# A quarter of layer 1's edge groups gathered from a table in SBUF

**Profile.** The page is one execution under the profiler, slowest core; times in us unless marked ns, Lnnn a source line. Parts: engine busy times, 40 slices in busy tenths (PEclk is TensorE's granted clock), DMA queues, the critical chain, the costliest instruction groups (busy, mean ns, idle before and its releaser), DMA issues. The chain is left out here.

```text
span 6326.3 us, 102706 instructions
## 1 busy us (share of the span) xinstructions
PE 4031.7 (64%) x15875; PEld 2923.5 (46%) x15876; DVE 3944.8 (62%) x9139; ACT 2577.2 (41%) x7541; POOL 3613.1 (57%) x3499
## 2 busy tenths in 40 slices
PE   0344117888888888669866666666666666349991
PEld 0232114555555555558645444454445444236660
DVE  7999986777777777634485555555555555553337
ACT  6555332222222222324345555555555555513331
POOL 3334436777777777442227777777777777362220
PEclk9755558999999999779886787766876677559995
DMA  3000003333333334334454444444444444353335
GB/s 95 8 17 17 0 8 103 108 108 107 108 108 106 106 105 107 98 105 114 110 149 114 114 114 114 114 114 114 114 112 114 114 113 114 101 193 88 91 94 176
DMA packets 377417, 633.80 MB, mean 100 GB/s; under 512 B 86020, under 2 KB 265656, under 8 KB 376984
## 3 DMA queue, kind: packets, MB, share of 16 engines
q0 software_dynamic: 160272, 441.47, 23.9%
q1 hardware_dynamic: 200088, 169.98, 10.9%
q10 hardware_dynamic: 16976, 21.50, 1.0%
HBM read 544.63 MB, written 90.93 MB: 100 GB/s over the span
## 5 line engine op out<-in xcount | busy, mean ns | idle before, releaser
L2239 POOL DMA_INDIRECT g_rows<-table,g_place x1664 | 1652.1, 993 | 537.6 <-issue 404.3
L2388 PE MATMUL ps<-g_rows,g_spot 128*128 128x258 f32 x3328 | 1234.1, 550 | 777.5 <-ACT g_rows L2349 773.0
L1001 POOL DMA_INDIRECT b_rows<-table,b_place x1248 | 1201.5, 963 | 418.4 <-issue 337.7
L2388 PEld LDWEIGHTS ps<-g_rows,g_spot 128*128 128x128 f32 x3328 | 930.0, 288 | 1015.3 <-issue 806.8
L2307 DVE TENSOR_TENSOR acc<-acc,ps 128x258 f32 x1664 | 704.9, 424 | 643.6 <-PE ps L2388 537.3
L1131 PE MATMUL ps<-b_rows,b_spot 128*128 128x256 f32 x3328 | 965.7, 403 | 220.4 <-DVE X L1036 214.4
L2349 ACT ACTIVATE g_rows<-g_rows,g_e 128x129 f32<-128x129 f32 x3328 | 994.9, 388 | 0.1
L1036 DVE TENSOR_TENSOR X<-X,ps 128x256 f32 x1664 | 700.2, 421 | 460.2 <-PE ps L1131 269.8
L1131 PEld LDWEIGHTS ps<-b_rows,b_spot 128*128 128x128 f32 x3328 | 539.2, 189 | 630.1 <-issue 590.2
L1819 PE MATMUL ps<-m_W,e_hT 128*128 x2616 | 766.3, 423 | 7.0 <-DVE e_z L1758 6.2
L555 POOL TENSOR_TENSOR mark<-keys 128x832 f32<-128x832 f32 (+2 forms) x130 | 340.3, 2618 | 572.9 <-DVE keys L637 572.9
(11 more groups left out here) (294 smaller groups left out, 5039.9 us busy)
## 6 DMA issues: line engine op xcount, KB each, us to landing
e_xb<-dram_sent SPq DMA_DIRECT2D x218, 129.0 KB, 2.0
g_src_rows<-sorted_src SPq DMA_DIRECT2D x208, 128.0 KB
g_rows<-table,g_place POOLq DMA_INDIRECT x1664
c_yr<-dram_back SPq DMA_DIRECT2D x98, 256.0 KB, 3.1
b_rows<-table,b_place POOLq DMA_INDIRECT x1248
m_W<-in_L_ffn_w_dram ACTq DMA_DIRECT2D x2, 8192.0 KB, 41.6
e_last_b<-in_L_ffn_b_dram SPq DMA_DIRECT2D x114, 128.0 KB, 4.6
e_last_b<-in_L_ffn_expert_b_dram SPq DMA_DIRECT2D x104, 128.0 KB, 4.3
```

The costliest lines, as they stand in the source:

```text
L1001: nc.gpsimd.indirect_dma_start(rows[:, far_n[j], k, :], None, dram["table0"][:, :], bass.IndirectOffsetOnAxis(place[:, j, k:k + 1], 0)).th ...
L2239: nc.gpsimd.indirect_dma_start(rows[:, q, k, :], None, dram["table1"][:, :], bass.IndirectOffsetOnAxis(place[:, q, k:k + 1], 0)).then_inc( ...
L2388: nc.tensor.matmul(bank[k % MAINS][:, 0:2 * HW], spot[:, q, k, :], rows[:, q, k, 0:2 * HW], start=True, stop=True).then_inc(summed, 1)
```

**Old kernel.**

| | us |
|---|---|
| time, median of 3 (range) | 6333.24 (6330.19 to 6334.39) |
| the profiled execution, its span | 6328.18, 6326.3 |
| layer 1's gathers, first and last start | 3259.3 to 5447.6 |
| TensorE, VectorE, ScalarE, GpSimd busy over the span | 4031.7, 3944.8, 2577.2, 3613.1 |
| VectorE busy in 3200 to 3220 us (combination), of 20 us | 19.75, at 201 GB/s of DMA |
| ScalarE busy in 5480 to 5500 us (`finish_heads`), of 20 us | 19.77, at 0 GB/s of DMA |

**Computes.**

```python
def head(Wh, bh, ah):
    h = x @ Wh.T + bh
    s_src = h @ ah[:D]
    s_dst = h @ ah[D:]
    score = s_src[src] + s_dst[dst]
    lrelu = jnp.where(score > 0, score, ALPHA * score)
    e = jnp.exp(-lrelu)
    row_sum = jax.ops.segment_sum(e, src, num_segments=n)
    num = jax.ops.segment_sum(e[:, None] * h[dst], src, num_segments=n)
    h_prime = num / row_sum[:, None]
    return jax.nn.elu(h_prime)
x = x + _L1_gnn_ref(_layernorm(x, axis=-1), edge_index, L1_gnn_W, L1_gnn_b, L1_gnn_a, 6250)
```

**Change tried.** Layer 1's projected rows are kept in SBUF too (`T1`, 50 x 262 floats per partition). To make room, the 49 tiles of X are stored to memory (`home`) during the combination, the space of X serves as the gather's row and one-hot buffers, and `finish_heads` loads X back. Four octs are in flight instead of two, and a round is four octs: one near, whose rows come from `T1` by two one-hot products per group into two PSUM banks and one copy per pair by ScalarE, and three far, gathered by GpSimd as before. VectorE builds the one-hot matrix group by group between the additions instead of eight in one instruction, and computes the next oct's scores after the fourth addition's place rather than between the octs.

```diff
 def gather_heads
-        OCT, RING = 8, 2
-        ROUNDS = SLOTC // (OCT * RING)
+        OCT, RING = 8, 4
+        FAR_OCTS = RING - 1
+        RATE_AT = 4
+        FIND_AFTER, COPY_AFTER = (0, 4, 8, 12), (4, 8, 12, 16)
+        room = c["X"][:, :, :].rearrange("p t d -> p (t d)")
+        rows = room[:, 0:ROWS_END].rearrange("p (q k w) -> p q k w", k=OCT, w=ROW1)
+        spot = room[:, ROWS_END:ROWS_END + RING * OCT * P].rearrange("p (q k n) -> p q k n", k=OCT, n=P)
...
+        def column(i, q):
+            return i * OCT if q == 0 else NEAR + (i * FAR_OCTS + (q - 1)) * OCT
...
             @block.gpsimd
-                def gather(i, q, first):
-                    pool.wait_ge(placed, i * RING + (q + 1))
+                def body(i, first, last):
+                    for q in range(1, RING):
+                        pool.wait_ge(placed, i * FAR_OCTS + q)
...
             @block.vector
+                def light(i, first):
+                    dve.wait_ge(near_in, i * 16 + 16)
+                    if not first:
+                        dve.wait_ge(found, i * PAIRS_OF)
+                    dve.sem_inc(turn, 1)
+                    for t in range(2):
+                        last = nc.vector.tensor_scalar(hot[:, t, :, :].rearrange("p k n -> p (k n)"), near_rows[:, :],
+                                                       pidx[:, t:t + 1], None, ALU.is_equal)
+                    last.then_inc(hot_ready, 1)
...
-                    nc.vector.tensor_tensor(spot[:, q, :, :], spread(iota[:, :], OCT),
-                                            widen(c["src"][:, bass.ds((i * RING + q) * OCT, OCT)], P),
-                                            ALU.is_equal).then_inc(spot_ready, 1)
+                def build(i, q, k):
+                    nc.vector.tensor_scalar(spot[:, q, k, :], iota[:, :], c["src"][:, bass.ds(column(i, q) + k, 1)],
+                                            None, ALU.is_equal).then_inc(spot_ready, 1)
...
-                def step(i, q, first):
-                    rate(i, q)
-                    if q + 1 < RING:
-                        build(i, q + 1, first)
-                    else:
-                        build(i + 1, 0, False)
-                    add(i, q, first and q == 0)
+                def body(i, first, last):
                     for q in range(RING):
+                        tiles = numbers(nc, mybir.EngineType.DVE, tid, column(i, q), OCT, NT)
+                        coming = not last or q + 2 < RING
+                        if coming:
+                            turn_spots(*ahead(i, q, 2), first and q + 2 < RING)
+                        if q == 0 and not last:
+                            light(i + 1, False)
+                        for k in range(OCT):
+                            if coming:
+                                build(*ahead(i, q, 2), k)
+                            if k == RATE_AT and (not last or q + 1 < RING):
+                                rate(*ahead(i, q, 1))
+                            add(i, q, k, tiles[k], first and q == 0)
+                rounds_of(dve, body)
...
             @block.scalar
+                def copy(i, p, first):
+                    if not first:
+                        act.wait_ge(summed, i * (RING * OCT) + (2 * p + 2 - RING * OCT))
+                    act.wait_ge(found, i * PAIRS_OF + (p + 1))
+                    act.sem_inc(turn, 1)
+                    nc.scalar.activation(rows[:, 0, 2 * p:2 * p + 2, :], found_pair, ACT.Copy).then_inc(near_copied, 1)
...
+                        if not last and (q - 1) * OCT + k in COPY_AFTER:
+                            copy(i + 1, COPY_AFTER.index((q - 1) * OCT + k), False)
...
             @block.tensor
+                def find(i, p, first):
+                    tiles = numbers(nc, mybir.EngineType.PE, near, (i * OCT + 2 * p) * 2, 4, NT)
+                    pe.wait_ge(hot_ready, i + 1)
+                    if not first or p > 0:
+                        pe.wait_ge(near_copied, i * PAIRS_OF + p)
+                    pe.sem_inc(turn, 1)
+                    for k in range(2):
+                        for t in range(2):
+                            last = nc.tensor.matmul(
+                                found_bank[k], hot[:, t, 2 * p + k, :],
+                                T1[:, bass.ds(tiles[2 * k + t], 1), 0:ROW1].rearrange("p a d -> p (a d)"),
+                                start=(t == 0), stop=(t == 1))
+                    last.then_inc(found, 1)
...
+                        if not last and (q - 1) * OCT + k in FIND_AFTER:
+                            find(i + 1, FIND_AFTER.index((q - 1) * OCT + k), False)
...
+                def body(i, first, last):
                     for q in range(RING):
+                        if not last or q + 2 < RING:
+                            pick(*ahead(i, q, 2), first and q + 2 < RING)
+                        total(i, q, first, last)
...
 def combine(nc, sem, bank, c, a, dram, layer, m, out=None):
...
+                    def store_x(i, s):
+                        sp.wait_ge(added, i * LOT + (s + 1))
+                        sp.dma_start(tile_rows(dram["home"], i * LOT + s), whole(i, s)).then_inc(x_out, 16)
...
-                    nc.vector.tensor_tensor(row[:, q, :], psR[q % 2], bias_rows[:, :], ALU.add).then_inc(row_ready, 1)
+                    nc.vector.tensor_tensor(row(i, s), psR[q % 2], bias_rows[:, :], ALU.add).then_inc(row_ready, 1)
...
 def finish_heads(nc, sem, c, dram, acc):
...
+            @block.sync
+            def _(sp):
+                for i in range(NLOT):
+                    sp.dma_start(X[:, i * LOT:(i + 1) * LOT, :], dram["home"][i * LOT * P:(i + 1) * LOT * P, :].rearrange(
+                        "(t p) d -> p t d", p=P)).then_inc(x_in[i], 16)
```

More of the change, by code:

```diff
@@ L68 @@
 ROW1 = 2 * HW + 2
+WIDE = ROW1 + 2
 SENT = D + 2
@@ L1881, in combine @@
         else:
-            WIDE = ROW1 + 2
+            T1 = c["T1"]
             W = sb("W", [HD, 2, D], F32)
@@ L1892, in combine @@
             xT = sb("xT", [P, LOT, KD, P], F32)
-            row = sb("row", [P, LOT, WIDE], F32)
             b_set = sem(f"c{L}_b_set")
@@ L1907, in combine @@
             ss_ready = sem(f"c{L}_ss_ready")
-            row_out = [sem(f"c{L}_row_out{s}") for s in range(LOT)]
+            row_out = sem(f"c{L}_row_out")
+            x_out = sem(f"c{L}_x_out")
             psT = [bank[3 + r][:, 0:D].rearrange("p (k n) -> p k n", k=KD) for r in range(2)]
@@ L1916, in whole, with row @@
             return X[:, bass.ds(i * LOT + s, 1), :].rearrange("p a d -> p (a d)")
+        def row(i, s):
+            return T1[:, bass.ds(i * LOT + s, 1), :].rearrange("p a d -> p (a d)")
         def normed(i, s):
@@ L1961, in store_row @@
                         sp.wait_ge(row_ready, i * LOT + (s + 1))
[L1962 to L1967, removed]
+                        sp.dma_start(tile_rows(dram["table1"], i * LOT + s), row(i, s)[:, 0:ROW1]
+                                     ).then_inc(row_out, 16)
+                    def store_x(i, s):
+                        sp.wait_ge(added, i * LOT + (s + 1))
+                        sp.dma_start(tile_rows(dram["home"], i * LOT + s), whole(i, s)).then_inc(x_out, 16)
+                    each_tile(sp, [(load_rows, 0), (store_row, 11), (store_x, 12)])
+                    sp.wait_ge(row_out, 16 * NT)
+                    sp.wait_ge(x_out, 16 * NT)
             @block.vector
@@ L1975, in _ @@
                     nc.vector.memset(c["ss"][:, NT, :], 0.0)
+                    nc.vector.memset(T1[:, NT, :], 0.0)
                     nc.vector.memset(WX[:, :, :], 0.0).then_inc(wx_set, 1)
@@ L2153, in _, with gather_heads @@
                     each_tile(pe, [(project, 12), (turn_x, 10)])
-def gather_heads(nc, sem, bank, c, dram, acc):
+def gather_heads(nc, sem, ps, bank, c, dram, acc):
     with ExitStack() as ctx, stage(nc, sem) as (sem, pool_sem):
         sb = lambda n, s, d: ctx.enter_context(nc.sbuf_tensor(f"g_{n}", s, d))
-        iota, pidx, tid = c["iota"], c["pidx"], c["tid"]
-        PICKS, SPLIT, MAINS = 2, 3, 4
-        OCT, RING = 8, 2
-        ROUNDS = SLOTC // (OCT * RING)
-        assert ROUNDS * OCT * RING == SLOTC
+        T1, iota, pidx, tid, near = c["T1"], c["iota"], c["pidx"], c["tid"], c["near"]
+        PICKS, SPLIT, MAINS, PAIRS_OF = 2, 3, 4, 4
+        OCT, RING = 8, 4
+        FAR_OCTS = RING - 1
+        RATE_AT = 4
+        FIND_AFTER, COPY_AFTER = (0, 4, 8, 12), (4, 8, 12, 16)
+        assert ROUNDS * OCT * RING == SLOTC and NEAR == ROUNDS * OCT
+        room = c["X"][:, :, :].rearrange("p t d -> p (t d)")
+        ROWS_END = RING * OCT * ROW1
+        rows = room[:, 0:ROWS_END].rearrange("p (q k w) -> p q k w", k=OCT, w=ROW1)
+        spot = room[:, ROWS_END:ROWS_END + RING * OCT * P].rearrange("p (q k n) -> p q k n", k=OCT, n=P)
         place = sb("place", [P, RING, OCT], I32)
-        rows = sb("rows", [P, RING, OCT, ROW1], F32)
-        spot = sb("spot", [P, RING, OCT, P], F32)
```

(180 more changed lines are left out.)

6 lines of the change are left out of this document (2 added, 4 removed).

**Forecast.** The prediction took VectorE, not GpSimd, as the limit at about 35 us a round: 52 rounds times (42 - 35) is 364 us off, less about 30 us of costs, net 330 off, near 6005 us, range 5840 to 6170.

**After the run.** Slower: a run takes 4.8% more time than it did.

The kernel with the change took 6630.69 us (median; 6626.80 to 6635.82) against 6331.72 us before in the same comparison (6328.05 to 6334.39). The ratio is 1.0476, with a 95% interval of 1.0463 to 1.0489: 299 us slower.

What follows compares the result with a forecast made beforehand.

Steps and rivals of the forecast that it cites:

- The failed step: In the layer-1 gather, VectorE becomes the limit at about 35 us a round instead of 42, 364 us off over 52 rounds.
- the additions' own gaps: On VectorE in the layer-1 gather, 148 us in the 500 us window, which the interleaved one-hot builds fill.
- GpSimd's relief: Layer-1 gather: 8 of every 32 gathers go; the remaining 24 cost GpSimd 30.4 us at 1.27 us each.
- VectorE's load: Per layer-1 gather round: 29.4 us busy, plus 5 to 6 us of gaps between some 85 short instructions.
- The stated way to a slower kernel: Layer-1 gather: full build and addition gaps, lower TensorE clock, finds stalling behind copies; 43 us a round, about 6420 us.
- TensorE's clock: In the layer-1 gather, denser work raises it from 0.73 toward layer 0's 1.00, leaving TensorE about 29 us a round.
- the near products stood at 0.23 us a record: On TensorE in each layer-1 gather round, 32 added records at 0.23 us take 7.4 us.
- The cost around the gather: Storing 6.4 MB during the combination, loading it in the last stage, and a longer pipeline fill: about 30 us in all.

**Why the prediction was wrong.**

**The main cause.** The kernel took 6630.7 us instead of 6331.7. The change left the gather a serial path and put more work on it. Once in every oct of eight groups VectorE makes no addition until TensorE brings the next sum, and that gap hardly shrank. The table has means over the octs that start between 3400 and 5000 us, worked out from the starts of the additions in each trace:

| kernel | time, us | from an oct's last addition (its end) to the next oct's first, us | from an oct's first to its last addition, us |
|---|---|---|---|
| before | 6331.7 | 4.7 | 5.4 |
| changed | 6630.7 | 4.4 | 7.1 |
| changed, picks behind the sums | 5922.9 | 1.9 | 6.3 |
| changed, matrix built half an oct earlier | 6002.9 | 1.5 | 7.1 |
| changed, without the near part's products and one-hots (one run) | 6417.1 | 4.6 | 5.9 |

Before, the gap was the way from the last addition over the landing of gathered rows, the scores and ScalarE's scaling to the first sum. The change took the scores out of it, but put TensorE's picks for the oct after next (small products that fetch each edge's source score) ahead of an oct's eight sums, and the turned one-hot matrix that they read is built by VectorE behind its last addition of the oct before. TensorE stood idle 3.3 us per oct ahead of the picks (446 us between 3400 and 5000 us). So the gap stayed, and the gain did not come: moving the picks, and nothing else, brought the round from 47.4 to 33.9 us. What makes the kernel slower than before is the other column. In the two octs of a round that carry the near products (those that fetch rows from the copy in SBUF) the additions take 8.0 and 8.7 us instead of 5.4, in the other two 5.9 and 5.8 us, with the scores now among them.

**The failed step: that VectorE's busy time and its own small gaps would be the round.** The prediction added up each engine's work, found VectorE the fullest, and took 35 us for the round. That sum holds only if the engines run beside each other; the wait from one oct to the next it put at nothing. One reading led there: it took the 148 us of 500 that VectorE idled ahead of its additions for the additions' own gaps, which the builds would fill. The profile before has 124.7 us of them ended by a sum from TensorE and only 22.7 us by the addition before. The diff showed the picks moved ahead of the sums and the matrix built at the head of an oct. Measured, an oct without near products took 11.4 us from last addition to last addition (4533.04 to 4544.42), of which 5.0 us were the way over matrix, picks and first sum to the next addition. Before, the picks stood behind the sums, and an oct took 10.5 us.

**GpSimd's relief: right, and of no use.** The prediction had 24 gathers a round at 1.27 us, 30.4 us. GpSimd was indeed relieved, 243 us busy of 500 instead of 378, and the 208 us that it then waited for TensorE's products show that the relief had nowhere to go. With the picks moved it issues a gather every 1.26 us for long stretches, and is busy 344 us of 500. At that rate 32 gathers would take 40.3 us (an estimate), more than the 33.9 us of that kernel's round, so its round needs the near octs. How much of its gain over the kernel before comes from the scores' new place and from four octs in flight no run shows.

**VectorE's load: right in kind, somewhat too large.** The builds do fill the additions' gaps: a build and an addition take 0.65 us together, no more than an addition in a chain took alone. The prediction said 29.4 us busy and 35 us in all for a round. With the picks moved it is (381 of 500, times 33.9) 25.8 us busy and 33.9 us in all. So the busy time was put too high by 3.6 us and the gaps too low: 8.1 us a round instead of 5 to 6. Of VectorE's 120 idle us in 4000 to 4500 us of that run, 54.2 us were waits for TensorE's sums ahead of additions (3.7 us a round) and 37.9 us stood ahead of the turned matrices, 0.53 to 1.03 us each. That the two errors nearly cancel, so that 35 us nearly fit the kernel with the picks moved, is in part luck.

**The stated way to a slower kernel: not the way it went.** The prediction named a round of 43 us from full gaps of build and addition, the lower clock and finds (the products that fetch near rows) that stall behind copies, for 6420 us. The round was longer, 47.4 us, and for another reason. The gaps were filled, TensorE's clock rose (0.73 to 0.82), and ahead of the near products it idled 0.6 us in 500. What the near part did cost is 4.1 us a round, by the run without its products and one-hots (6417.1 us, 43.3 us a round). In the sum the near products stood at 0.23 us a record, 7.4 us a round, as in layer 0; they took 0.32 us, 10.3 us a round, and 0.29 us with the picks moved. That 6417 lies next to 6420 is chance: that kernel has no finds.

**TensorE's clock: as expected in direction.** The prediction expected it to rise with denser work. It stood at 0.73 before, 0.82 with the change and 0.90 with the picks moved, where TensorE was busy 317, 351 and 430 us of 500. These are means over stretches at both of its levels: a record of the sums takes 0.38 us at the higher (2.4 GHz) and up to 0.77 us at the lower (1.2 GHz). By the Trainium skill, page "TensorE: Matmul & The Clock Gate", Part 1, activity releases the throttle. The traces agree: moving the picks changed only the order of the work, and the clock rose with TensorE's busy time. So the clock followed the waits; that it made none of them is not tested apart.

**The cost around the gather: put too high.** 30 us were allowed; 15.9 us came ahead of the first addition and 1.5 us behind the last.

The accounts close: 52 rounds times (47.39 less 41.93) is 284 us, plus 17 us, is 301 us, as the spans of the two profiled executions differ; the median times differ by 299 us.

**What to carry to other kernels.**

Busy times bound a pipelined loop from below; here the pace was set by a closed path through the in-order streams of two engines. Before trusting a sum of loads, take each instruction that waits and look at what stands ahead of its producer on the other engine, and read what ended an engine's idle time before calling it a gap that work can fill. Here the look-ahead step (the picks) belonged behind the work that was already ready. When no engine is near full, as here with 0.70 for the fullest, look for one wait that comes back once per iteration, and move one of its two ends. A change can remove such a wait and put another of the same length in its place.

**What was not expected of the hardware.**

VectorE starts a 128x128 one-hot build 0.34 us after a 0.42 us addition has begun, and the next addition 0.31 us later, so that a pair takes 0.65 us; additions alone, each waiting for the last, also take 0.65 us. The build costs nothing in that place. VectorE is idle for 0.53 us ahead of each turned matrix, and for 1.03 us at the loop's end, which is 2.6 us of a round of 33.9 us. The profile names no wait there; the trace has one load of eight tile numbers into registers in each oct, 0.60 us long, so that load is the likely cause, which no run tested.
